# The feed-forward of one sequence and the attention of the next in one phase

## Chip, core and metric

One core of one Trainium2 chip runs the whole program. The metric is the device time of one execution in microseconds (us); smaller is better.

## What is computed

The input `x` has 8 sequences of 1024 tokens with 256 features, in float32. Each sequence passes four blocks, each with a layer norm before and after it and a residual sum. LN is a layer norm without scale.

```python
x = x + LN(attention(LN(x)))
x = x + LN(experts(LN(x)))
x = x + LN(mamba_both_ways(LN(x)))
x = x + LN(bitlinear(LN(x)))

def attention(x):
    Q, K, V = (heads_of(x @ W.T + b) for W, b in ((Wq, bq), (Wk, bk), (Wv, bv)))
    S = einsum('nqhd,nkhd->nhqk', Q, K) * scale
    O = einsum('nhql,nlhd->nqhd', softmax(S), V)
    return O.reshape(n, s, e) @ Wo.T + bo

def bitlinear(x):
    h = x @ (Wfc + low_rank).T
    return square(maximum(h, 0)) @ Wproj.T
```

`heads_of` makes 16 heads of 16 features of a token. The einsum of the scores runs over the heads of one token, so the scores are a 16x16 matrix for each token and not one over the sequence. The heads are then put together in another order (head first), so the last product needs the outputs of all tokens. Sequences don't touch each other.

## The kernel before

The program is written engine by engine. Semaphores between the five engines set the order, and each engine runs its own list in the order written. A `Phase` is a stretch of such lists that ends with a barrier of all engines, which also clears the semaphores of the phase. Before the loop over the sequences there is a phase that prepares the weights and one that loads `x` of the first sequence and normalizes it into `xnext`. Then each sequence has two phases.

The attention phase works by tiles of 128 tokens, eight in a sequence. TensorE transposes the normalized tokens (`xn_tensor`), projects a tile to queries, keys and values (`project`, L580 to L587, with the biases added by a matmul with ones), VectorE multiplies queries by keys (`products`, L677), TensorE sums the products over the 16 features by 16 matmuls with the identity (L603, the scores), VectorE takes the maximum and subtracts it (`maxima`, L688 and L693), ScalarE takes the exponential (L658), GpSimd multiplies by the values (`probs_v`, L536), and VectorE sums that (`outputs`, L697), takes the reciprocal of the softmax's sum (L719) and multiplies by it (L723). The reciprocals lie in PSUM:

```python
def recips(i):
    return bank(2 + i % 2)[:, 0:H]
```

VectorE's order in a tile is `products(i + 1)`, `maxima(i)`, `outputs(i - 1)`. The outputs of a tile go to `o_scr` in DRAM (L557). When all eight are there, they come back in the other order (L563), are transposed (L614), multiplied by Wo (L629), normalized and added to `x` (L729, L420, L440, L464).

The second phase holds the experts, the two mamba scans (L1192 the scan on VectorE, L1818 its inputs on GpSimd), and the feed-forward called bitlinear. In the list of TensorE the feed-forward stands at the end: `up(s)` (L1486) makes one of 16 steps (8 for each half of 512 tokens), ScalarE takes the maximum with 0 (L1692) and the square (L1701), and `bit_down(n)` (L1500) makes one of eight tiles of the result, which ScalarE copies to `ytok` (L1705). The order is: two up steps, the output product of the last mamba unit (L1357), six up steps, four down tiles, the transposes of the other half (L474), eight up steps, four down tiles. Beside it VectorE closes the mamba block for the first 512 tokens (L1218, L420, L448, L454, L440; GpSimd L430, L432 and L464), and normalizes `x` of the next sequence into `xnext`. At the end VectorE and GpSimd close the feed-forward (L420, L440, L464), SyncE stores the result, and the barrier follows.

SyncE issues the transfers in one list: the weights of the experts `wgT` and `wuT` at the start of the attention phase (L552, L553), `wdn` at the start of the next one, and the attention's weights and the next `x` at the start of the feed-forward.

Of the kernel before, what the change touches and what calls it, by code (L numbers as in the profile page):

```python
# [73 lines left out]
def build(nc, a, out):  # L74
    ctx = ExitStack()
    with ctx:
# [59 lines left out]
        prodS = [area((24 + 16 * i) * KB, D, H * H) for i in range(2)]  # L136
        prodO = [area((56 + 16 * i) * KB, H, D, H) for i in range(2)]
        qs, vs, Es = [[area((88 + 2 * n + i) * KB, D, H) for i in range(2)] for n in range(3)]
        brow = area(96 * KB, 3 * C, dt=BF16)[0:PARTS, :]
        xin = area(104 * KB, NT, C)  # L140
        xnext = area(56 * KB, NT, C)
        On = [area((124 + i) * KB, C) for i in range(2)]
# [42 lines left out]
        WpT = area(12 * KB, NF, C)  # L185
        r2 = [area(64 * KB, NF, CH), area(112 * KB, NF, CH)]
# [10 lines left out]


        x_out = ctx.enter_context(nc.semaphore("x_out"))
# [29 lines left out]
        with Phase(nc, "loaded spilt halved made parted scaled ternary bit_t bit_c low_mm low_ev comb_mm "  # L229
# [18 lines left out]
            def _(sp):  # L248
# [17 lines left out]
                sp.dma_start(brow_scr.rearrange("n (a c) -> a n c", a=1), brow16).then_inc(x_out, 16)  # L266
                sp.dma_start(sel_scr, sel16).then_inc(x_out, 16)
                sp.wait_ge(spilt, 32)
# [3 lines left out]
                sp.wait_ge(x_out, 16 * NCH)  # L272
# [140 lines left out]
        def ln_stats(dve, s, src, c, nth, made=None, before=None):  # L413


# [9 lines left out]
        def ln_rstd(pool, s, c, nth):  # L425

            aggr, rs_done = s[1:3]
            rs = rstd[:, c * CT:(c + 1) * CT]
# [5 lines left out]
        def ln_apply(dve, s, src, c, nth, dst=ytok):  # L434

            aggr, rs_done, centred, applied = s[1:5]
# [56 lines left out]
        with Phase(nc, "x_in0 x_in1" + CLOSE) as (block, sems):  # L493
            x_in0, x_in1, *cs = sems

            @block.sync
            def _(sp):
                load_x(sp, 0, (x_in0, x_in1))
                sp.wait_ge(x_in0, 16)
                sp.wait_ge(x_in1, 16)  # L500

            @block.vector
            def _(dve):
                for c, x_in in enumerate((x_in0, x_in1)):
                    dve.wait_ge(x_in, 16)
                    ln_stats(dve, cs, xin, c, c)
                for c in range(NCH):
                    ln_apply(dve, cs, xin, c, c, xnext)

            @block.gpsimd  # L510
            def _(pool):
                for c in range(NCH):
                    ln_rstd(pool, cs, c, c)


        for seq in range(NSEQ):

            with Phase(nc, "brow_in moe_in qk_mm v_mm q_ev v_ev qk_prod s_sum mx_made s_sub exp_done es_made "  # L520
                       "rs_made pv_prod pv_sum last_prod last_sum o_made o_out0 o_out1 an_in0 an_in1 an_in2 an_in3 an_t ant_ev "
                       "wo_mm wo_ev" + CLOSE, also=(x_out,)) as (block, sems):
                (brow_in, moe_in, qk_mm, v_mm, q_ev, v_ev, qk_prod, s_sum, mx_made, s_sub, exp_done, es_made,
                 rs_made, pv_prod, pv_sum, last_prod, last_sum, o_made, o_out0, o_out1, an_in0, an_in1, an_in2, an_in3, an_t, ant_ev,
                 wo_mm, wo_ev, *cs) = sems
                added, xn_ready = cs[5], cs[7]
# [1375 lines left out]
```

## Time and profile before

| | |
|---|---|
| time, median of 3 runs | 6943.76 us (6942.53 to 6958.48) |
| the profiled execution | 6943.87 us, its span 6942.6 us |
| mean granted TensorE clock | 0.928 of full speed |
| TensorE busy | 5725.2 us, 82% |
| VectorE busy | 5312.0 us, 77% |
| GpSimd busy | 4162.7 us, 60% |
| ScalarE busy | 3130.9 us, 45% |

The program has a long serial middle (the scans) and shorter stages around it, so shares over the span say little of one stage. The views used below are the busy time of the engines by stretches of time, the instructions of one engine in order of time, and the rows of one line. Times in them are from the start of the span. PE is TensorE, DVE VectorE, ACT ScalarE, POOL GpSimd, SPq the queue of SyncE. A float32 matmul is two instructions in the trace. The brackets at the end of a row tell how long the engine was idle before it and what released it.

### The profile page before, as it was taken

To read this page: it belongs to the slowest core of one execution; us is meant where nothing else is said; L and a number is where in the kernel's file an instruction comes from. 1 tells how busy PE (TensorE), PEld (TensorE's weight loads), DVE (VectorE), ACT (ScalarE), POOL (GpSimd) and SP (SyncE) were. 2 spreads that over 40 slices of the span, in tenths; PEclk is the share of its full clock that TensorE was granted. 3 is DMA by queue.
4 is the path that set the end of the run, shared out by engine and by line. 5 is a ranking of instruction groups with operands and counts; after the bars stand their busy time and mean duration, and the time that the engine had idled before them with its cause. 6 is when DMAs were issued, how large, how long until landed. Compare 5 with 4: busy or idle time off the path is not lost. (4 is left out here: it accounts for less than half of the span.)

```text
span 6942.6 us, 58760 instructions
## 1 busy us (share of the span) xinstructions
PE 5725.2 (82%) x18476; PEld 3300.7 (48%) x18476; DVE 5312.0 (77%) x6056; ACT 3130.9 (45%) x6566; POOL 4162.7 (60%) x2530
## 2 busy tenths in 40 slices
PE   5788797887888887878779787798877988778887
PEld 3444464443544445544455444554445544455444
DVE  5589964899648995499854998649986499764996
ACT  1157621675116751167512665127741277412773
POOL 2168841787408974188640886409864198542994
PEclk8899998999999998999989999899998999989999
DMA  2011110111101111011110111101111011110111
GB/s 89 19 35 48 44 47 18 40 47 45 44 16 44 50 52 37 16 43 45 50 37 16 43 46 49 37 16 46 47 49 43 7 50 46 46 43 13 47 47 46
DMA packets 245227, 278.34 MB, mean 40 GB/s; under 512 B 144906, under 2 KB 202162, under 8 KB 239028
## 3 DMA queue, kind: packets, MB, share of 16 engines
q1 hardware_dynamic: 244916, 274.59, 12.2%
q8 instruction: 147, 2.41, 0.1%
q14 instruction: 164, 1.34, 0.1%
HBM read 253.47 MB, written 21.07 MB: 40 GB/s over the span
## 5 line engine op out<-in xcount | busy, mean ns | idle before, releaser
L1818 POOL TENSOR_TENSOR wk<-wk 128x1024 f32<-128x1024 f32 x1024 | 2381.5, 2359 | 21.5 <-DVE wk L1202 12.7
L1192 DVE TENSOR_TENSOR_SCAN wk<-ps,wk 128x1024 f32<-128x1024 f32 x1024 | 2313.9, 2278 | 91.2 <-ACT ps L1678 58.8
L1391 PE MATMUL ps<-wk,ident 128*128 128x512 f32 x4096 | 2033.4, 624 | 24.7 <-DVE wk L1212 24.1
L1678 ACT ACTIVATE ps<-wk,Aneg 128x255 f32<-128x255 f32 x4096 | 1701.9, 462 | 705.2 <-DVE wk L1192 694.2
L430 POOL TENSOR_SCALAR rstd<-mv 128x4 f32<-128x4 f32 x146 | 38.2, 261 | 2026.1 <-DVE mv L423 2026.1
L1391 PEld LDWEIGHTS ps<-wk,ident 128*128 128x128 f32 x4096 | 750.7, 200 | 656.1 <-issue 609.6
L1202 DVE TENSOR_TENSOR wk<-wk,ps 128x1024 f32<-128x1024 f32 x800 | 957.8, 1197 | 11.0 <-issue 10.9
L536 POOL TENSOR_TENSOR wk<-wk 128x4096 f32<-128x4096 f32 x64 | 529.7, 8283 | 269.7 <-ACT wk L658 269.7
L1334 PE MATMUL ps<-xnp,inT 128*128 128x256 f32 (+1 forms) x2048 | 561.5, 400 | 82.7 <-ACT wk L1556 62.7
L1386 PE MATMUL ps<-wk,sel 112*128 112x256 bf16 x800 | 230.1, 288 | 479.3 <-DVE wk L1202 469.7
L1334 PEld LDWEIGHTS ps<-xnp,inT 128*128 128x128 f32 x2048 | 397.6, 199 | 331.1 <-issue 118.5
L1758 POOL TENSOR_TENSOR wk<-wk 128x1024 f32<-128x1024 f32 x224 | 521.1, 2361 | 3.2
L1053 DVE TENSOR_TENSOR wk<-wk,ps 128x512 f32<-128x512 f32 x192 | 131.4, 688 | 462.4 <-PE ps L1437 461.6
L603 PE MATMUL ps<-wk,ident 128*128 128x256 f32 x2048 | 459.1, 382 | 3.9 <-DVE wk L677 3.9
L1386 PEld LDWEIGHTS ps<-wk,sel 112*128 112x128 bf16 x800 | 77.6, 97 | 804.4 <-DVE wk L1202 755.5
L1175 DVE SCALAR_TENSOR_TENSOR wk<-ps,convw,wk 128x256 f32<-128x256 f32 x768 | 370.1, 483 | 69.0 <-ACT wk L1590 49.3
L603 PEld LDWEIGHTS ps<-wk,ident 128*128 128x128 f32 x2048 | 383.8, 190 | 63.5 <-DVE wk L677 7.1
L1431 PE MATMUL ps<-xnp,wk 128*128 128x512 f32 x768 | 397.6, 642 | 19.8 <-PEq L71 19.8
L1437 PE MATMUL ps<-xnp,wk 128*128 128x512 f32 x768 | 370.2, 604 | 0.0
L677 DVE TENSOR_TENSOR wk<-wk,ps 128x4096 f32<-128x4096 f32 x64 | 282.3, 4416 | 101.3 <-ACT wk L641 101.3
L1646 ACT ACTIVATE wk<-ps 128x512 f32<-128x512 f32 x192 | 114.7, 597 | 527.5 <-PE ps L1431 527.5
L1297 PE MATMUL ps<-wk 128*128 128x256 f32 x1536 | 346.1, 382 | 0.0
(183 smaller groups left out, 7101.9 us busy)
## 6 DMA issues: line engine op xcount, KB each, us to landing
wk<-bc_scr SPq DMA_DIRECT2D x312, 512.0 KB, 3.6
wk<-in_wgT SPq DMA_DIRECT2D x8, 1536.0 KB, 6.4
wk<-in_wuT SPq DMA_DIRECT2D x8, 1536.0 KB, 9.5
wk<-in_wdn SPq DMA_DIRECT2D x8, 1536.0 KB, 6.6
wk<-in_x SPq DMA_DIRECT2D x18, 512.0 KB, 4.6
o_scr<-wk SPq DMA_DIRECT2D x64, 128.0 KB, 3.0
wk<-o_scr SPq DMA_DIRECT2D x32, 256.0 KB, 3.5
wk<-wf_scr SPq DMA_DIRECT2D x8, 1024.0 KB, 4.8
```

Source lines behind the costliest of these rows:

```text
L536: return engine.tensor_tensor(prodO[i % 2][:, heads], Es[i % 2][:, heads].rearrange("p q (a k) -> p q a k", a=1).broadcast_to([P, n, D, H] ...
L603: mm = nc.tensor.matmul(bank(i % 2)[:, 0:H * H], ident[:], prodS[i % 2][:, d, :], start=(d == 0), stop=(d == D - 1))
L1175: V.scalar_tensor_tensor(out=o, in0=x[:, s:s + MC], scalar=convw[:, d, e, TAPS - 1 - j:TAPS - j], in1=o, op0=ALU.mult, op1=ALU.add)\
L1192: V.tensor_tensor_scan(h, in_time(d, flat(decay(m))), h, 0.0, ALU.mult, ALU.add).then_inc(scanned, 1)
L1202: V.tensor_tensor(hc[w % RC], hb[m % DS], col(c_row()).broadcast_to([P, NDI, MC]), ALU.mult)\
L1334: mm = nc.tensor.matmul(o, inT[:, d, k, row:row + P], xnp[:, k, x0:x0 + (XW if kind == X else MC)], start=(k == 0), stop=(k == KC - 1))
L1391: mm = nc.tensor.matmul(bank(j), ident[:], h[:, 2 * j:2 * j + 2, :] .rearrange("p e t -> p (e t)"), start=first, stop=last)
L1431: mm = nc.tensor.matmul(bank(s % 2), wgT[:, k, j * P:(j + 1) * P], xnT[:, k, c * CH:(c + 1) * CH], start=(k == 0), stop=(k == KC - 1))
L1437: mm = nc.tensor.matmul(bank(2 + s % 2), wuT[:, k, j * P:(j + 1) * P], xnT[:, k, c * CH:(c + 1) * CH], start=(k == 0), stop=(k == KC - 1))
L1678: nc.scalar.activation(decay(m)[:, e, rest(d)], dl[g % 2][:, e, rest(d)], ACT.Exp, scale=Aneg[:, d, e, n:n + 1]).then_inc(dA_done, 1)
L1758: nc.gpsimd.tensor_tensor(hb[n], hb[n], col(Bb[j % 2][:, i, :]).broadcast_to([P, NDI, MC]), ALU.mult).then_inc(pw, 1)
L1818: nc.gpsimd.tensor_tensor(hb[n], du[g % 2], col(Bb[j % 2][:, n % NB, :]) .broadcast_to([P, NDI, MC]), ALU.mult).then_inc(dbu, 1)
```

## The change

The first phase now holds the load of `x`, its norm and the whole first attention. After that each sequence has one phase: experts, mamba, and then the feed-forward together with the attention of the next sequence (`then` is true for all but the last). TensorE's list weaves the up steps and down tiles between the attention's tiles: the first eight up steps beside the first two projections, a down tile behind each of the scores 0 to 3, the second eight up steps behind the scores 4, 5 and 6, and the last four down tiles behind the scores 7.

The places in SBUF and PSUM are dealt out anew, so that both fit. In PSUM the scores have one bank where they had two, and the values one where they had two; the tokens of the next sequence are transposed tile by tile through bank 7 into `xnr`. The squares `r2` have one buffer where they had two. The reciprocals of the softmax's sums no longer lie in PSUM: they are written over the sums in SBUF (`es`). The loads of `x` move to the phase's start, those of `wgT` and `wuT` behind the heads' reload, that of `sel` to the next phase.

```diff
-        r2 = [area(64 * KB, NF, CH), area(112 * KB, NF, CH)]
+        r2 = area(104 * KB, NF, CH)
...
+            def s_slot():
+                return bank(0)[:, 0:H * H]
+
+            def v_slot():
+                return bank(1)[:, 0:C]
...
+            def x_slot():
+                return bank(7)[:, 0:KC * P]
...
-                def recips(i):
-
-                    return bank(2 + i % 2)[:, 0:H]
...
+                def transposed(i):
+
+                    pe.wait_ge(x_applied, i + 1)
+                    if i:
+                        pe.wait_ge(x_ev, i)
+                    for k in range(KC):
+                        mm = nc.tensor.transpose(x_slot()[:, k * P:(k + 1) * P], xnext[:, i, k * P:(k + 1) * P], ident[:])
+                    mm.then_inc(x_mm, 1)
...
+                def scores(i):
+
+                    pe.wait_ge(qk_prod, i + 1)
+                    if i:
+                        pe.wait_ge(s_sub, i)
...
-                        nc.vector.reciprocal(recips(i), es[:, i % 2, :]).then_inc(rs_made, 1)
+                    nc.vector.reciprocal(es[:, i % 2, :], es[:, i % 2, :]).then_inc(rs_made, 1)
...
-                        nc.vector.tensor_tensor(o, o, recips(i).rearrange("p (q a) -> p q a", a=1)
-                                                .broadcast_to([P, H, D]), ALU.mult).then_inc(o_made, 1)
+                    nc.vector.tensor_tensor(o, o, es[:, i % 2, :].rearrange("p (q a) -> p q a", a=1)
+                                            .broadcast_to([P, H, D]), ALU.mult).then_inc(o_made, 1)
...
-            UP_FIRST, DOWN_FIRST = 2, 4
...
+            UP_AT = {4: (8, 9, 10), 5: (11, 12, 13), 6: (14, 15)}
+            DOWN_AT = {0: (0,), 1: (1,), 2: (2,), 3: (3,), 7: (4, 5, 6, 7)}
+            XN_AT = 4
...
+                    for i in range(2, NT):
+                        if then:
+                            if i + 1 < NT:
+                                products(i + 1)
+                            maxima(i)
+                            outputs(i - 1)
+                        if i == 4:
+                            f_close(0, "stats")
+                        if i == 5:
+                            f_close(0, "apply")
+                    if then:
+                        outputs(NT - 1)
+                    f_close(1, "stats")
+                    f_close(1, "apply")
+                    if then:
+                        dve.wait_ge(f_added, NT)
+                        dve_close()
...
+                    for i in range(NT):
+                        if then:
+                            scores(i)
+                            if i + 2 < NT:
+                                transposed(i + 2)
+                        if i == XN_AT:
+                            pe.wait_ge(relu_done, NF)
+                            pe.wait_ge(f_ev, CT)
+                            xn_tensor(pe, mcs, 0, 5, (4, 5))
+                        for s in UP_AT.get(i, ()):
+                            up(s)
+                        for n in DOWN_AT.get(i, ()):
+                            bit_down(n)
+                        if then and i + 2 < NT:
+                            att_project(i + 2)
+                    if then:
+                        heads()
+                        pe_close()
...
+                    for i in range(NT):
+                        if then:
+                            if i + 2 < NT:
+                                x_evac(i + 2)
+                            exps(i)
+                            if i + 1 < NT:
+                                spread_v(i + 1)
+                        if i == XN_AT:
+                            xn_scalar(act, mcs, 0, 0, (4, 5))
+                        for s in UP_AT.get(i, ()):
+                            relu(s)
```

The first place is TensorE's list around tile 4 of the attention. Before, the second half of the feed-forward stands in one piece (L474 transposes, L1486 the eight up steps, L1500 the last four down tiles) ahead of the barrier:

```order
L1486 MATMUL ps<-xnp,wk 128x512 x4
L1357 MATMUL ps<-WcT,wk 128x256 x8
L1486 MATMUL ps<-xnp,wk 128x512 x12
L1500 MATMUL ps<-wk 128x256 x32
L474 MATMUL ps<-ident,ytok 128x128 x8
L1486 MATMUL ps<-xnp,wk 128x512 x16
L1500 MATMUL ps<-wk 128x256 x32
L68 UNCONDITIONAL_BRANCH
```

In the changed kernel (L608 the scores, L584 the transposes of a tile, L1670 a down tile, L1656 the up steps, L594 to L600 a projection, L477 the transposes of the other half), from the scores of tile 3 on:

```order
L608 MATMUL ps<-wk,ident 128x256 x16
L584 MATMUL ps<-ident,wk 128x128 x2
L1670 MATMUL ps<-wk 128x256 x8
L594 MATMUL ps<-wk 128x512 x2
L595 MATMUL ps<-wk,ones 128x512
L599 MATMUL ps<-wk 128x256 x2
L600 MATMUL ps<-wk,ones 128x256
L608 MATMUL ps<-wk,ident 128x256 x16
L584 MATMUL ps<-ident,wk 128x128 x2
L477 MATMUL ps<-ident,ytok 128x128 x8
L1656 MATMUL ps<-xnp,wk 128x512 x6
L594 MATMUL ps<-wk 128x512 x2
```

The feed-forward's steps now stand between the scores of one tile and the projection of a later one, and no barrier parts them.

The second place is VectorE's list for one tile. Before (L688 and L693 the maxima, L709 the softmax's sum, L697 the sum over keys, L719 the reciprocal, L723 the last product):

```order
L677 TENSOR_TENSOR wk<-wk,ps 128x4096
L688 TENSOR_REDUCE mx<-ps 128x16
L693 TENSOR_TENSOR wk<-ps,mx 128x256
L709 TENSOR_REDUCE es<-wk 128x16
L697 TENSOR_REDUCE wk<-wk 128x256
L719 RECIPROCAL ps<-es 128x16
L723 TENSOR_TENSOR wk<-wk,ps 128x256
```

and in the changed kernel:

```order
L700 TENSOR_TENSOR wk<-wk,ps 128x4096
L711 TENSOR_REDUCE mx<-ps 128x16
L716 TENSOR_TENSOR wk<-ps,mx 128x256
L734 TENSOR_REDUCE es<-wk 128x16
L720 TENSOR_REDUCE wk<-wk 128x256
L744 RECIPROCAL es<-es 128x16
L748 TENSOR_TENSOR wk<-wk,es 128x256
```

The order is the same, but the last product, which read one input from SBUF and one from PSUM, now reads both from SBUF.

The third place is ScalarE's list at tile 4 of the changed kernel (L649 the copy of the transposed tile, L669 the exponential, L663 the values, L486 the copies of the other half's transposes, L1883 and L1892 maximum and square):

```order
L649 COPY wk<-ps 128x256
L669 ACTIVATE wk<-wk 128x256
L663 COPY wk<-ps 128x256
L486 COPY xnp<-ps 128x512 x2
L1883 ACTIVATE wk<-ps 128x512 x2
```

The copies that the up step 8 waits for stand behind the exponential of tile 4; before there was no attention ahead of them.

## Rows read from the trace of the kernel before

**Rows 1.** Busy time by stretches: feed-forward; tile loop of the attention; its end.

```profile
core 0: us, PE busy (x) PEld busy (x) DVE busy (x) ACT busy (x) POOL busy (x), PEclk, DMA share, GB/s
877.00:948.00 71.00, 61.42 (x219) 40.32 (x217) 27.91 (x90) 21.91 (x42) 17.17 (x25) 1.00 0.15 52
...
970.00:1041.00 71.00, 70.51 (x289) 52.16 (x287) 63.02 (x44) 7.06 (x20) 58.83 (x7) 1.00 0.09 10
1041.00:1085.00 44.00, 13.38 (x56) 10.04 (x56) 28.11 (x56) 3.40 (x9) 17.11 (x16) 0.68 0.16 33
```

**Rows 2.** TensorE in order of time: start us, us, engine, line, op.

```profile
878.02 3.60 PE L1486 MATMUL ps<-xnp,wk 128*128 128x512 f32 x8
881.45 3.62 PE L1357 MATMUL ps<-WcT,wk 128*128 128x256 f32 x16
...
928.94 14.08 PE L1500 MATMUL ps<-wk 128*128 128x256 f32 x64 [1.72 <-ACT wk L1701]
951.05 1.94 PE L474 MATMUL ps<-ident,wk 128*128 128x128 f32 x8 [8.02 <-PEq L71]
954.25 3.65 PE L580 MATMUL ps<-wk,xnp 128*128 128x512 f32 x4 [1.26 <-ACT xnp L483]
...
1005.39 7.17 PE L603 MATMUL ps<-wk,ident 128*128 128x256 f32 x32
1012.40 1.88 PE L580 MATMUL ps<-wk,xnp 128*128 128x512 f32 x4
...
1015.80 7.17 PE L603 MATMUL ps<-wk,ident 128*128 128x256 f32 x32
...
1062.97 1.51 PE L614 MATMUL ps<-ident,wk 128*128 128x128 f32 x6 [21.93 <-DMA wk<-o_scr]
```

**Rows 3.** VectorE in order of time: one tile, and the end of the last.

```profile
991.85 0.41 DVE L688 TENSOR_REDUCE mx<-ps 128x16 f32<-128x256 f32 x1
...
992.97 4.41 DVE L697 TENSOR_REDUCE wk<-wk 128x256 f32<-128x4096 f32 x1
997.30 0.25 DVE L719 RECIPROCAL ps<-es 128x16 f32<-128x16 f32 x1
997.65 0.42 DVE L723 TENSOR_TENSOR wk<-wk,ps 128x256 f32<-128x256 f32 x1
997.99 4.42 DVE L677 TENSOR_TENSOR wk<-wk,ps 128x4096 f32<-128x4096 f32 x1
1002.32 0.42 DVE L688 TENSOR_REDUCE mx<-ps 128x16 f32<-128x256 f32 x1
...
1056.48 0.42 DVE L723 TENSOR_TENSOR wk<-wk,ps 128x256 f32<-128x256 f32 x1
```

**Rows 4.** GpSimd in order of time, in the same tile.

```profile
993.25 8.83 POOL L536 TENSOR_TENSOR wk<-wk 128x4096 f32<-128x4096 f32 x1 [1.63 <-ACT wk L658]
```

**Rows 5.** VectorE and GpSimd at once; the third row is line L440 (min/median/max ns).

```profile
827.91 4.66 POOL L1818 TENSOR_TENSOR wk<-wk 128x1024 f32<-128x1024 f32 x2
...
831.07 1.65 DVE L440 TENSOR_SCALAR ytok<-xt,mv,rstd 128x256 f32<-128x256 f32 x1
...
L440 DVE TENSOR_SCALAR ytok<-xt,mv,rstd x160: 401/410/2441, 228.4 to 6892.4; 128x256 f32<-128x256 f32 x160
...
887.55 1.67 DVE L448 SCALAR_TENSOR_TENSOR ytok<-ytok,mv,lnw 128x256 f32<-128x256 f32 x4
887.61 0.52 POOL L430 TENSOR_SCALAR rstd<-mv 128x4 f32<-128x4 f32 x1 [31.13 <-DVE mv L423]
...
892.85 0.23 POOL L430 TENSOR_SCALAR rstd<-mv 128x4 f32<-128x4 f32 x1 [3.52 <-DVE mv L423]
```

**Rows 6.** TensorE in the first attention: first scores and first heads.

```profile
110.66 7.17 PE L603 MATMUL ps<-wk,ident 128*128 128x256 f32 x32
...
209.66 1.51 PE L614 MATMUL ps<-ident,wk 128*128 128x128 f32 x6 [21.70 <-DMA wk<-o_scr]
```

**Rows 7.** DMA issues: times, KB each, us to landing.

```profile
wk<-in_wuT SPq DMA_DIRECT2D x8, 1536.0 KB, 9.5
```

More of the change, by code:

```diff
@@ L490, in load_x @@
                              .rearrange("i p c -> p i c")).then_inc(x_in[c], 16)
[L493 to L506, printed above, removed]
+        ATTENTION = " ".join((
+            "x_in0 x_in1 moe_in x_mm x_ev qk_mm v_mm q_ev v_ev qk_prod s_sum mx_made s_sub exp_done es_made "
+            "rs_made pv_prod pv_sum last_prod last_sum o_made o_out0 o_out1 an_in0 an_in1 an_in2 an_in3 an_t ant_ev "
+            "wo_mm wo_ev", closing("x_"), closing("a_")))
@@ L775, in build @@
+        for seq in range(NSEQ):
             STEPS = [(c, j) for js in (range(NE // 2, NJ), range(NE // 2)) for c in range(NCH) for j in js]
@@ L1269, in _, with f_close @@
                     finish(NU - 1)
+                    def f_close(n, what):
+                        c = 1 - n
+                        if what == "stats":
+                            ln_stats(dve, fcs, ytok, c, n, f_ev, n * CT)
+                        else:
+                            ln_apply(dve, fcs, ytok, c, n)
+                    if then:
+                        x_stats, x_apply, products, maxima, outputs, dve_close = dve_att(dve)
+                        x_stats(0)
+                        x_stats(1)
@@ L1282, in _ @@
[L1282 to L1284 removed]
+                    close_step(0, "stats0", 3, 1)
+                    if then:
+                        x_apply(0)
+                        x_apply(1)
+                    close_step(0, "apply0", 3, 1)
+                    close_step(0, "stats1", 3, 1)
+                    if then:
+                        products(0)
@@ new lines, in _ @@
+                    close_step(0, "apply1", 3, 1)
+                    if then:
+                        products(1)
+                        maxima(0)
+                    close_step(0, "stats2", 3, 1)
+                    if then:
+                        products(2)
+                        maxima(1)
+                        outputs(0)
+                    close_step(0, "apply2", 3, 1)
+                    for i in range(2, NT):
+                        if then:
+                            if i + 1 < NT:
+                                products(i + 1)
+                            maxima(i)
+                            outputs(i - 1)
+                        if i == 4:
+                            f_close(0, "stats")
+                        if i == 5:
+                            f_close(0, "apply")
@@ L1286, in _ @@
+                    if then:
+                        outputs(NT - 1)
+                    f_close(1, "stats")
+                    f_close(1, "apply")
+                    if then:
+                        dve.wait_ge(f_added, NT)
+                        dve_close()
                 @block.tensor
```

610 lines of the change are left out of this document (352 added, 258 removed).

## Prediction

> **What bounds the kernel now.** I first read the busy time by stretches [rows 1]. The feed-forward keeps TensorE busy for 61.4 of 71 us while VectorE does 27.9. The attention's loop keeps TensorE busy for 70.5 of 71 us, and VectorE for 63. So these two stages cannot simply lie over each other: both want TensorE. What can be saved is the time in which TensorE does nothing: at the end of the attention it works for 13.4 of 44 us [rows 1], and between the two phases it waits 8.0 us and then runs its next matmuls slowly (3.65 us for four that take 1.88 in the loop) [rows 2]. Then I read the instructions of TensorE in order, for prices [rows 2], then one tile of VectorE [rows 3] beside GpSimd [rows 4]. Times below are on the clock of the first sequence's end; the six other transitions look the same, and the last sequence has no attention behind it.
>
> **Prices.** TensorE [rows 2]: an up step 1.72 us (two from 878.02 to 881.45); the output product 3.5; a down tile 3.5 (14.08 for four); the scores of a tile 7.0 to the next instruction, 7.2 until VectorE has the sum; a projection 3.4 (1012.40 to 1015.80); the transposes of one tile 0.5 (half of the eight, and at full clock half of their 1.94); those of the other half 0.9. VectorE [rows 3]: a tile takes 10.47 us from one maximum to the next, of which the product is 4.33 and the rest, maxima and outputs, 6.14; the last product of the outputs starts 5.8 us after the maximum. GpSimd [rows 4]: it starts 1.40 us after the maximum and takes 8.83, so it ends 10.23 after it.
>
> **The edit with the open price: the reciprocals.** They move from PSUM to SBUF, and the last product of each tile then reads two SBUF inputs while GpSimd is in the middle of its 8.83 us. No row of before has this pair. The nearest: L440, which takes 0.40 us alone, took 1.65 when it met a pair of GpSimd products, and ended 0.15 us behind the end of that pair (832.57); its longest took 2.44, about one GpSimd instruction [rows 5]. L440 has only one SBUF tensor as input. A VectorE instruction with two, L448, was running when GpSimd's L430 began, and this took 0.52 us instead of 0.23 [rows 5]. So the bounds of the stall are 0 (the pair shares) and 10.23 - 5.8 = 4.4 us a tile (VectorE waits until GpSimd ends). I take 4.4, since both nearest rows show a wait for the whole instruction or something like it. The Trainium skill, page "SBUF — State Buffer", section "Who interferes with whom", says that a VectorE instruction with two SBUF inputs contends with a GpSimd instruction that reads SBUF, and that whoever came first holds the shared ports for its whole instruction. By that rule the stall is 4.4 us and the sum the one below; without it the sum is that of the first rival. The trace agrees for the other form of instruction; for this one no run here shows it.
>
> With the stall the last product ends 10.6 us after the maximum, the next product 4.33 later: VectorE's tile takes **14.9 us** instead of 10.47.
>
> **The sum for one transition.** TensorE starts the feed-forward at 878.0 as before. Ahead of the first scores stand eight up steps (13.7), the output product (3.5), two transposes and two projections (7.8): 903.0. VectorE's work ahead of that is six groups of four small instructions like L448 at about 1.7 us [rows 5] behind the output product (885) and one product of 4.4, so 900: TensorE decides. The scores of tile 0, transposes, a down tile, a projection, and the scores of tile 1 take 7.0 + 0.5 + 3.5 + 3.4 + 7.2, so the maximum of tile 1 (call it m1) stands at 924.5. From here VectorE decides: m2 = m1 + 10.6 + 1.4 (a closing step) + 4.3 = 940.8, m3 = 955.7, m4 = 970.6. TensorE's own tile is 14.4, so it just keeps up. At tile 4 the up step 8 waits for copies of ScalarE that stand behind the exponential of tile 4, 2.9 us after m4, so TensorE idles about 5 us, from 968.6 to 973.5. Then three up steps, a projection and the scores of tile 5 (5.2 + 3.4 + 7.2) give m5 = 989.3. I add 1 us for a lower clock behind that idle time (bounds: 0, and about 2, if four instructions take 3.65 for 1.88 twice over [rows 2]). m6 = m5 + 10.6 + 2.2 (a closing step) + 4.3 = 1007.4, m7 = m6 + 10.6 = 1018.0. Two outputs remain, 6.1 and, with half of the last product on VectorE itself, 7.8: 1032. The last four down tiles (13.8 behind the scores 7) are hidden by these. From the last product of the outputs to the first heads it took 6.1 us before (1056.90 to 1062.97) [rows 2, 3], so the heads start at 1038.2 instead of 1062.97: **24.8 us saved in each of seven transitions**, 173.6 in all.
>
> The first attention has no feed-forward to hide anything. It begins about 4.7 us earlier (no barrier behind the norm, so first scores at 106 instead of 110.66 [rows 6]), so m1 = 106 + 18.1 = 124.1, m7 = 124.1 + 6 x 14.9 = 213.5, last outputs 14.2 later, heads 6.1 later: 234 instead of 209.66 [rows 6]: **24 us lost**. The last sequence has one buffer of squares less, so its second half waits for a copy, and the final store lies before a barrier: 2 us lost.
>
> Edits at nothing: ScalarE's additional copies (0.4 each) fit its idle time, since it works for 7 of 71 us of the loop [rows 1]. SyncE's list: the next `x` now comes at the start of the phase, long before it is needed. The feed-forward's first store stands between the last two heads' stores, both long due. The second store and then `wgT` and `wuT` stand behind the heads' reload; the last lands 9.5 us after its issue [rows 7], and some 22 us of heads and norms follow (1062.97 to 1085 before). With that cover gone it would be up to 9.5 us a sequence. The closing of the feed-forward's second half (about 6.4 us behind 1032) ends before the first product with Wo. More semaphores to clear at a barrier: below 1 us, and one barrier less per sequence, which is in the sum.
>
> Sum against the profiled execution, which took 6943.87 us (median 6943.76, the same): 6943.87 - 173.6 + 24 + 2 = **6796 us**, 2.1% less.
>
> **The rivals.**
> 1. *No stall between VectorE and GpSimd.* Then TensorE's list decides throughout: from 903.0, eight scores, six transposes and projections, eight down tiles, eight up steps and 0.9 are 56 + 23.4 + 28 + 13.7 + 0.9 = 122, plus a wait of 1.5 at tile 4, so the last down tile ends at 1026 and the outputs with it; heads at 1032.3. That saves 30.6 x 7 = 214, the first attention saves 2: **6729 us**. For it: L448 was never seen waiting itself. Against it: L440's waits. Chance 0.21.
> 2. *ScalarE's single list holds TensorE up further* (copies, exponentials, maxima with 0 in strict order, with one bank for the values and one for the scores). If each of the tiles 1 to 6 lost about 1.7 us more, 10 us of each transition are gone: **6866 us**. Against it: ScalarE is nearly idle, and my schedule leaves 2 to 4 us between its copies and their readers. Chance 0.09.
> 3. *Slower: the clock.* If the mixed list, with its short waits, ran at the lower of the two clock levels (1.2 GHz instead of 2.4), as the four matmuls behind the barrier did, TensorE's 146 us of a transition would double: 146 - 25 = 121 us lost seven times, **about 7770 us**. It decides from the point at which 25 of the 146 us run at the low level. Against it: feed-forward and loop were granted 1.00 [rows 1], and no wait in the sum is longer than 5 us. Chance 0.04.
> 4. *No net effect:* a wait at the heads' reload or at the loads of the experts' weights eats what the weave saves, within 21 us (0.3% of the time, about what a measurement of this kernel can tell). Chance 0.04.
>
> **The numbers.** The forecast has 0.62; its own range is 6765 to 6830 (clock and ScalarE's order, up to 4 us a transition either way, the first attention 5). The range of 6720 to 6836 takes in rival 1 and leaves out 2, 3 and 4, 0.17. Faster: 0.62 + 0.21 + 0.09 = 0.92; same 0.04; slower 0.04.
>
> **What would show it.** In the profile of the changed kernel: the last product of a tile (L748) takes about 4.8 us instead of 0.42 and ends with GpSimd's product; at 0.42, rival 1. Maxima in the first attention come every 14.9 us. TensorE's granted clock stays near 1.00 in the mixed stretch. TensorE idles about 5 us ahead of the up step 8. The heads start 160 us after the first up step (185 before). If the maxima come in steps of over 16 us with L748 short, the cause is one I did not see.

## The result, and the profile after

The changed kernel takes **6770.6 us** (median of 4 runs, 6764.6 to 6772.7), the kernel before 6943.2 us beside it: a ratio of 0.975, 95% interval 0.973 to 0.977, so 2.5% faster. Forecast were 6796 us, in a range of 6720 to 6836. The profiled execution took 6764.61 us, its span 6762.8, which is 179.8 below the span of before.

| | before | after |
|---|---|---|
| span of the profiled execution | 6942.6 us | 6762.8 us |
| mean granted TensorE clock | 0.928 | 0.936 |
| TensorE busy | 5725.2 us | 5730.1 us |
| VectorE busy | 5312.0 us | 5500.6 us |
| GpSimd busy | 4162.7 us | 4159.8 us |

The same transition in TensorE's order of time (start us, us, engine, line, operation; in brackets the idle time before it and what ended it). The first up step stands at 900.84, which was 878.02 before [rows 2]:

```profile
900.84 3.60 PE L1656 MATMUL ps<-xnp,wk 128*128 128x512 f32 x8
...
925.43 7.07 PE L608 MATMUL ps<-wk,ident 128*128 128x256 f32 x32
...
981.66 7.17 PE L608 MATMUL ps<-wk,ident 128*128 128x256 f32 x32
988.67 0.38 PE L584 MATMUL ps<-ident,wk 128*128 128x128 f32 x2
988.89 1.04 PE L477 MATMUL ps<-ident,ytok 128*128 128x128 f32 x8
994.74 8.19 PE L1656 MATMUL ps<-xnp,wk 128*128 128x512 f32 x12 [4.82 <-ACT xnp L486]
...
1013.39 5.32 PE L1656 MATMUL ps<-xnp,wk 128*128 128x512 f32 x12
...
1039.30 13.98 PE L1670 MATMUL ps<-wk 128*128 128x256 f32 x64
1060.54 1.51 PE L617 MATMUL ps<-ident,wk 128*128 128x128 f32 x6 [7.26 <-DMA wk<-o_scr]
```

TensorE works without a gap from the first up step to 989.9, waits 4.82 us ahead of up step 8, and runs the twelve matmuls behind that wait in 8.19 us instead of the 5.32 of the next tile. The heads come 159.7 us behind the first up step; before it was 185.0.

VectorE in the same stretch: one tile, and the last products of the last two tiles.

```profile
962.66 0.41 DVE L711 TENSOR_REDUCE mx<-ps 128x16 f32<-128x256 f32 x1
...
963.78 4.41 DVE L720 TENSOR_REDUCE wk<-wk 128x256 f32<-128x4096 f32 x1
968.10 0.24 DVE L744 RECIPROCAL es<-es 128x16 f32<-128x16 f32 x1
968.45 4.68 DVE L748 TENSOR_TENSOR wk<-wk,es 128x256 f32<-128x256 f32 x1
973.06 4.41 DVE L700 TENSOR_TENSOR wk<-wk,ps 128x4096 f32<-128x4096 f32 x1
977.39 0.41 DVE L711 TENSOR_REDUCE mx<-ps 128x16 f32<-128x256 f32 x1
...
1046.46 0.43 DVE L748 TENSOR_TENSOR wk<-wk,es 128x256 f32<-128x256 f32 x1
...
1054.20 0.42 DVE L748 TENSOR_TENSOR wk<-wk,es 128x256 f32<-128x256 f32 x1
```

GpSimd in the same tile:

```profile
964.06 8.79 POOL L531 TENSOR_TENSOR wk<-wk 128x4096 f32<-128x4096 f32 x1 [7.23 <-ACT wk L669]
```

The last product (L748) started at 968.45 and ended at 973.13, and GpSimd's product ended at 972.85. It took 4.68 us where L723 took 0.42 [rows 3]. At 1046.46 GpSimd's last product had 0.12 us left, at 1054.20 none was running: there it takes 0.43 and 0.42 us, as before. The maxima come every 14.73 us.

Busy time by stretches, to set beside [rows 1]:

```profile
core 0: us, PE busy (x) PEld busy (x) DVE busy (x) ACT busy (x) POOL busy (x), PEclk, DMA share, GB/s
...
925.00:955.00 30.00, 30.00 (x129) 23.09 (x128) 18.63 (x18) 6.56 (x15) 17.48 (x5) 1.00 0.00 1
955.00:985.00 30.00, 30.00 (x130) 23.26 (x129) 29.72 (x19) 3.51 (x10) 16.84 (x3) 1.00 0.09 10
985.00:1015.00 30.00, 25.18 (x88) 16.21 (x87) 25.07 (x21) 6.29 (x14) 12.87 (x5) 0.89 0.08 9
1015.00:1061.00 46.00, 38.74 (x158) 29.18 (x157) 42.89 (x38) 8.86 (x19) 28.92 (x13) 0.97 0.20 37
1061.00:1086.00 25.00, 13.67 (x55) 9.83 (x54) 14.35 (x44) 4.06 (x10) 9.99 (x15) 0.70 0.44 164
```

TensorE is busy for the whole of the first two slices, VectorE for 18.6 of 30 us in the first and 29.7 in the second. The granted clock is 1.00 in both; it is 0.89 in the slice that holds the wait ahead of up step 8, and 0.97 in the one that holds the wait of 7.26 us ahead of the heads.

**Where the time went.** I cut each execution at two events that both kernels have: the first up step of a sequence and the first heads of an attention. That gives four parts, which add up to the span (us; each part is good to about 0.1):

| kernel | to the first heads | 7 transitions, up step to heads | 8 stretches, heads to next up step | end | span |
|---|---|---|---|---|---|
| before | 209.7 | 1300.1 | 5358.6 | 74.2 | 6942.6 |
| after | 230.7 | 1119.6 | 5336.0 | 76.5 | 6762.8 |
| difference | +21.0 | -180.5 | -22.6 | +2.3 | -179.8 |

Each row is one execution, and the executions of one kernel differ too: those of the kernel before took 6929.9 to 6958.5 us beside the changed kernel, and the medians differ by 172.6 us where these two executions differ by 179.3.

The transitions, the first attention and the end are terms of the prediction. The stretches of experts and scans are not: the work in them was not changed, only places in memory and loads, and they gained 22.6 us. A wait of VectorE shows where. At the output product of each scan unit (L1218 before) VectorE takes up what TensorE has summed. The line's waits in the kernel before, with sum and count (45.3 us of the first row are the one wait in each feed-forward, which is not in the stretches; the second is inside the scans):

```profile
  PE ps L1357: 49.3, 16
  PE ps L1361: 29.6, 18
```

and the same line, now L1352, in the kernel after:

```profile
  PE ps L1526: 26.6, 16
  PE ps L1530: 6.5, 4
```

The difference of the second rows, 23.1 us, is close to the 22.6 us that the stretches gained. One such place in the kernel before, TensorE's matmuls ahead of it:

```profile
3044.28 3.62 PE L1391 MATMUL ps<-wk,ident 128*128 128x512 f32 x4
3047.69 1.91 PE L1357 MATMUL ps<-WcT,wk 128*128 128x256 f32 x4
3049.40 0.92 PE L1361 MATMUL ps<-PxT,xnp 128*128 128x256 f32 x2
3050.15 1.03 PE L1357 MATMUL ps<-WcT,wk 128*128 128x256 f32 x4
```

VectorE's output product behind them:

```profile
3056.07 0.69 DVE L1218 TENSOR_TENSOR ytok<-ps,pb 128x512 f32<-128x512 f32 x1 [1.67 <-PE ps L1361]
```

and the same place on TensorE in a sequence of the kernel after:

```profile
1334.72 3.48 PE L1560 MATMUL ps<-wk,ident 128*128 128x512 f32 x4
1337.99 1.17 PE L1526 MATMUL ps<-WcT,wk 128*128 128x256 f32 x4
1339.00 0.59 PE L1530 MATMUL ps<-PxT,xnp 128*128 128x256 f32 x2
1339.43 1.03 PE L1526 MATMUL ps<-WcT,wk 128*128 128x256 f32 x4
```

Before, the granted clock was 0.51 of full speed from 3047.7 to 3050.1, so that four matmuls that take 1.03 us at full clock took 1.91, and VectorE then waited 1.67 us for the output product. After, the clock was 0.52 up to 1338.0 and 0.87 in the microsecond behind that, the four took 1.17 us, and VectorE did not wait. Whether that was chance or an effect of the change is what the last experiments ask.

### The profile page after: what moved, and what is told of

Same layout as the page of the kernel before. It is cut to its first block and busy times, and to the rows that moved or that the text cites. A ratio compares the mean times of both kernels' runs of the same rounds, so it can differ in the third digit from the quotient of the medians.

```text
span 6762.8 us, 58689 instructions
## 1 busy us (share of the span) xinstructions
PE 5730.1 (85%) x18476; PEld 3301.7 (49%) x18476; DVE 5500.6 (81%) x6032; ACT 3132.0 (46%) x6598; POOL 4159.8 (62%) x2526
## 5 line engine op out<-in xcount | busy, mean ns | idle before, releaser
L2030 POOL TENSOR_TENSOR wk<-wk 128x1024 f32<-128x1024 f32 x1024 | 2382.9, 2360 | 12.6 <-DVE wk L1336 3.5
L432 POOL TENSOR_SCALAR rstd<-mv 128x4 f32<-128x4 f32 x128 | 31.4, 245 | 1547.0 <-DVE mv L424 1547.0
L1336 DVE TENSOR_TENSOR wk<-wk,ps 128x1024 f32<-128x1024 f32 x800 | 957.4, 1197 | 11.0 <-issue 10.9
L608 PE MATMUL ps<-wk,ident 128*128 128x256 f32 x2048 | 463.2, 385 | 4.1 <-DVE wk L716 4.1
L608 PEld LDWEIGHTS ps<-wk,ident 128*128 128x128 f32 x2048 | 388.9, 192 | 68.5 <-issue 7.2
L1781 ACT ACTIVATE wk<-ps,convb,convw 128x256 f32<-128x256 f32 x224 | 126.5, 565 | 440.1 <-PE ps L1503 440.1
```

The source lines that it names most:

```text
L608: mm = nc.tensor.matmul(s_slot(), ident[:], prodS[i % 2][:, d, :], start=(d == 0), stop=(d == D - 1))
L1336: V.tensor_tensor(hc[w % RC], hb[m % DS], col(c_row()).broadcast_to([P, NDI, MC]), ALU.mult)\
L2030: nc.gpsimd.tensor_tensor(hb[n], du[g % 2], col(Bb[j % 2][:, n % NB, :]) .broadcast_to([P, NDI, MC]), ALU.mult).then_inc(dbu, 1)
```

## Experiments

Each kernel is timed beside runs of the kernel before on the same chip. Ratios are to those (0.975 is the changed kernel), with their 95% intervals. The kernel before took 6943.2 us beside the changed kernel and 6934.9, 6940.0 and 6945.0 us beside the three groups of experiments, so times of different groups can differ by some 10 us for that reason alone; the ratios tell. "Stretches" and "transitions" are the parts of the table above.

### The reciprocals alone, in the kernel before

```diff
-nc.vector.reciprocal(recips(i), es[:, i % 2, :])
+nc.vector.reciprocal(es[:, i % 2, :], es[:, i % 2, :])
-nc.vector.tensor_tensor(o, o, recips(i).rearrange(
+nc.vector.tensor_tensor(o, o, es[:, i % 2, :].rearrange(
```

(The sum of a tile also waits for the product of two tiles earlier, since the sums are now overwritten.)

> The kernel before with one edit: the reciprocals are written over the sums in SBUF, as the change does it, and nothing else. Theory A (VectorE waits for GpSimd's instruction): the last product takes about 4.7 us in six tiles of each attention, the maxima come every 14.7 us instead of 10.47, so 6 x 4.26 = 25.6 us are lost in each of eight attentions: 6943 + 205 = about 7148 us. Theory B (VectorE has 8 of 71 us free in the loop, and these take up a part): 8 x (25.6 - 8) = 141 us lost, about 7084 us. Theory C (no wait for GpSimd): 6943 us, within 0.3%.

Measured: 7129.6 us, ratio 1.0275 (1.0261 to 1.0289), that is 195 us more. The last product in this kernel (min/median/max in ns):

```profile
L725 DVE TENSOR_TENSOR wk<-wk,es x64: 424/4696/4728, 135.3 to 6374.3; 128x256 f32<-128x256 f32 x64
```

Theory A holds: 195 us of the 205 expected. The cut of the trace gives 23.8 us in the first attention and 22.4 in each of the seven transitions, where 25.6 were expected, and 5.3 in the stretches; so VectorE's 8 idle us took up about 3 of the 25.6. This one edit costs 2.8% where nothing else pays for it.

### Two ways to take the wait out of the changed kernel

The last product issued one product later, when GpSimd has ended:

```diff
                             products(i + 1)
+                            scaled(i - 2)
                             maxima(i)
                             outputs(i - 1)
```

> The changed kernel with one edit: the last product of a tile's outputs (two SBUF inputs) is issued one product later, at a time when GpSimd's product of the tile has ended (10.23 us behind the maximum; the last product would stand at about 10.1). Theory A (VectorE waits for GpSimd's whole instruction, and this wait sets the pace): the last product takes 0.42 us in all tiles, the maxima of the first attention come every 10.5 to 11 us instead of 14.73 (about 24 us saved there), and in a transition TensorE's list decides behind the second maximum, so that the heads start about 157 us behind the first up step instead of 159.7 (3 us saved seven times): about 6725 us against the changed kernel's 6770.6. Theory B (the stall is real, but in the transitions TensorE or ScalarE decides anyway): only the first attention gains, about 6747 us. Theory C (the last product is slow for its own form, not for GpSimd): it stays at 4.7 us and the time at 6770 us.

The reciprocals back in PSUM, with the order as in the change:

```diff
+def recips(i):
+    return bank(7)[:, KC * P + i % 2 * H:KC * P + (i % 2 + 1) * H]
...
+dve.wait_ge(x_ev, min(i + 4, NT))
-nc.vector.reciprocal(es[:, i % 2, :], es[:, i % 2, :])
+nc.vector.reciprocal(recips(i), es[:, i % 2, :])
...
+if i >= 4:
+    pe.wait_ge(o_made, i - 3)
```

> The changed kernel with the reciprocals back in PSUM, in the free half of the bank in which the tokens are transposed (with waits that keep the three engines out of that bank at the same time); the order of the work stays as in the change. Theory A (the two SBUF inputs make the wait): the last product takes about 0.42 us, as before the change, although GpSimd's product is running; the time is that of the kernel with the last product issued later, about 6725 us; the added waits cost less than 1 us a tile. Theory B (the wait comes from another part of the change, as the order of VectorE's list or GpSimd's start): it stays near 4.7 us, and the time near 6770 us.

Measured: **6721.4 us** (0.9686, 0.9673 to 0.9699) for the first, **6707.3 us** (0.9664, 0.9651 to 0.9677) for the second. In the first, VectorE in the first attention:

```profile
138.69 0.42 DVE L711 TENSOR_REDUCE mx<-ps 128x16 f32<-128x256 f32 x1 [0.91 <-PE ps L608]
...
144.31 4.36 DVE L700 TENSOR_TENSOR wk<-wk,ps 128x4096 f32<-128x4096 f32 x1
148.58 0.62 DVE L751 TENSOR_TENSOR wk<-wk,es 128x256 f32<-128x256 f32 x1
150.11 0.42 DVE L711 TENSOR_REDUCE mx<-ps 128x16 f32<-128x256 f32 x1 [0.91 <-PE ps L608]
```

and GpSimd beside it:

```profile
140.10 8.82 POOL L531 TENSOR_TENSOR wk<-wk 128x4096 f32<-128x4096 f32 x1 [2.60 <-ACT wk L669]
```

GpSimd ended at 148.92 and the product at 149.20: the same product that took 4.68 us now had 0.34 us left to wait, and waits those. Only the last product of tile 5, issued where no `products` is left to stand ahead of it, still takes 4.7 us. In the second kernel it starts in the middle of GpSimd's product, reads PSUM, and waits for nothing; the next instruction is L443, the applied norm, and it is this one that now waits until GpSimd ends (933.17 + 8.81 = 941.98):

```profile
937.57 0.42 DVE L754 TENSOR_TENSOR wk<-wk,ps 128x256 f32<-128x256 f32 x1
937.90 5.20 DVE L443 TENSOR_SCALAR ytok<-xt,mv,rstd 128x256 f32<-128x256 f32 x4
```

with GpSimd beside it:

```profile
933.17 8.81 POOL L534 TENSOR_TENSOR wk<-wk 128x4096 f32<-128x4096 f32 x1 [2.80 <-ACT wk L674]
```

The first of the four instructions ended at 942.13. The same four, where GpSimd had just ended, in the changed kernel:

```profile
957.04 1.37 DVE L443 TENSOR_SCALAR ytok<-xt,mv,rstd 128x256 f32<-128x256 f32 x4
```

Theory A holds for both kernels as to the wait. Its sum of 6725 us is met in part by luck, since three of its sizes were off. The first attention gained 15.9 and 18.1 us where 24 were expected: the maxima come every 11.42 us, not 10.5 to 11, because each now waits 0.9 us for TensorE's scores (rows above). The stretches lost 11.7 and 14.3 us that nobody had in the sum. And the transition was sized wrongly: 3 us each expected, 6.2 and 7.3 gained. With the wait gone TensorE's list decides, and its gap ahead of up step 8 and the slow matmuls behind it shrink too (kernel with the reciprocals in PSUM):

```profile
976.63 5.42 PE L1662 MATMUL ps<-xnp,wk 128*128 128x512 f32 x12 [1.57 <-ACT xnp L486]
```

against 4.82 us and 8.19 us after: 3.25 + 2.77 = 6.0 us.

### ScalarE's order at tile 4

```diff
+                        if i == XN_AT:
+                            xn_scalar(act, mcs, 0, 0, (4, 5))
                         exps(i)
                         if i + 1 < NT:
                             spread_v(i + 1)
-                        if i == XN_AT:
-                            xn_scalar(act, mcs, 0, 0, (4, 5))
```

> The changed kernel with one edit in ScalarE's list: the two copies that up step 8 needs stand ahead of the exponential of tile 4 instead of behind it. Theory A (TensorE's idle time of 4.8 us ahead of up step 8, and the slow matmuls behind it, 8.19 us for twelve that take 5.32 at the next tile, delay the maximum of tile 5 and all that follows): TensorE idles about 1.5 us there, VectorE's own list then sets the maximum of tile 5 about 4.9 us earlier, the heads start 155 us behind the first up step instead of 159.7: 7 x 4.9 = 34 us, about 6736 us against 6770.6. Theory B (the chain to the heads runs through VectorE alone, and TensorE's idle time is its slack): within 5 us of 6770.

Measured: 6756.7 us (0.9742, 0.9729 to 0.9756). The gap at up step 8:

```profile
993.85 5.42 PE L1656 MATMUL ps<-xnp,wk 128*128 128x512 f32 x12 [1.16 <-ACT xnp L486]
```

The transitions fell by 35.8 us (154.8 each; 155 and 34 us expected), so theory A holds for the path. The time does not follow: 0.9742 is not to be told from the changed kernel's 0.975, because the stretches, which this edit doesn't touch, rose from 5336.0 to 5364.4. All five runs, 6753.5 to 6768.3, lie above the 6736 expected, so this loss is not one execution's alone.

Both edits together:

> The kernel with the reciprocals in PSUM (6707 us) plus ScalarE's two copies ahead of the exponential of tile 4. Theory A (in the transition only TensorE's list is left, 139.5 us of work from the first up step with one gap of 1.57 us ahead of up step 8): the gap falls to about 1 us, the heads start 152 us behind the first up step instead of 152.5, some 4 us in all: 6703 us, not to be told from 6707. Theory B (the gain of the other order, 4.9 us a transition in the changed kernel, is independent of the stall): 34 us, 6673 us.

Measured: 6728.2 us (0.9697, 0.9684 to 0.9710), more than the 6707.3 without the second edit. The transitions gained 3.3 us of the 4 expected (1068.3 to 1065.0), so the two gains overlap, as theory A says. The stretches rose by 24, to 5374.4: twice now an improvement of the transitions has been lost in code that it doesn't touch.

### Is the time of the stretches the change's?

First, everything later by one product in the first attention (`products(0, prodO[1])` ahead of `products(0)`), in the changed kernel and in the kernel before:

> The changed kernel with one product more in the first attention (computed once more into a place that nobody reads yet), so that all that follows comes 4.4 us later. Nothing of the experts and scans is touched. Theory A (in the stretch from the heads to the next first up step the time depends on where TensorE's clock happens to fall, and so on when the stretch begins): the eight stretches, 5336.0 us in the changed kernel, sum to another value, by 5 to 25 us, and the total is not 4.4 us above. Theory B (the 22.7 us that these stretches gained are an effect of the change itself): they stay within 3 us of 5336, total 6775 us.

> The kernel before with one product more in the first attention alone, so that all that follows comes 4.4 us later. Theory A (the clock's place sets the time of the stretch from the heads to the next first up step): the eight stretches, 5358.6 us in the kernel before, sum to another value, by 5 to 25 us either way, as the kernels with the same code there gave 5336 to 5364. Theory B (they belong to the kernel): within 3 us of 5358.6, and the total is 4.4 us above the kernel before.

Measured: 6773.2 us in the changed kernel (0.9761, 0.9748 to 0.9774), the stretches 5340.6 in all; 6958.1 us in the kernel before (1.0026, 1.0016 to 1.0036), the stretches 5362.6. The first heads came 6.1 and 7.1 us later, not 4.4. Neither sum moved by 5 us, so theory A in the form that I wrote down falls; but neither stayed within 3. The single stretches of the kernel before did move: the first from 668.4 to 673.9, the fourth from 673.4 to 666.8. So the time of a stretch is no property of the kernel's code there, but this test didn't settle the sum. Nor do single traces show all of it: by its median the kernel before with the product is 18.1 us above the runs beside it (6940.0), and its 11 runs spread from 6941.6 to 6969.7, while the two traces differ by 12.6 us (7.1 ahead of the first heads, 1.7 in the transitions, 3.9 in the stretches).

The second test aims at the wait itself: VectorE takes up the output product of a unit one state (about 3.5 us) later.

```diff
-OUT_PE, OUT_DVE = {3: (0, 0), 4: (0, 1), 5: (1, 0), 6: (1, 1)}, 8
+OUT_PE, OUT_DVE = {3: (0, 0), 4: (0, 1), 5: (1, 0), 6: (1, 1)}, 9
```

> The kernel with the reciprocals in PSUM and the copies first (6728 us, its eight stretches of experts and scans 5374.4 us in all, with 40.7 us in 25 waits of VectorE for the output product of the unit before, 1.6 us each) with one edit in the scans: VectorE takes up that output product one state later (about 3.5 us). Theory A (the stretches differ between kernels by these waits alone, which come up where TensorE's clock is low just ahead of them): the waits are gone, the stretches sum to 5334 to 5340 us, the total falls by 35 to 40 us to about 6690. Theory B (TensorE needs the bank of that output product for its next work, and now waits itself for as long; or the time is lost elsewhere): the stretches stay above 5360 us, 6728 us.

> The same edit alone in the kernel before (VectorE takes up the output product of a unit one state later); there the waits for it were 29.6 us in 18. Theory A (what the stretches of experts and scans gained with the change, 22.7 us, were these waits, which have nothing to do with the change): the stretches fall from 5358.6 to about 5330 us and the kernel from 6940 to about 6912. Theory B (the gain there belongs to the change, as the barrier that is gone or the moved loads): about 5358 and 6940 us.

> The same edit alone in the changed kernel, where these waits were 6.5 us in 4. Theory A: it has nearly nothing to gain, the stretches go from 5336.0 to about 5330 us, and the time from 6770.6 to about 6764; the two kernels, before and changed, with this edit then differ by their transitions, the first attention and the end alone, -180.5 + 21 + 2.3 = -157 us. Theory B: the edit gains as much here as in the kernel before (some 28 us), so that it is another thing than those waits.

The waits of that line in the kernel with both edits:

```profile
  PE ps L1536: 40.7, 25
  PE ps L1532: 25.6, 15
```

and with this edit added:

```profile
  PE ps L1532: 23.2, 8
```

| kernel | waits, second row | stretches | time, ratio |
|---|---|---|---|
| after | 6.5 | 5336.0 | 6770.6 |
| after, product later (shift) | 10.9 | 5340.6 | 6773.2 |
| reciprocals in PSUM | 14.5 | 5350.3 | 6707.3 |
| last product later | 24.2 | 5347.8 | 6721.4 |
| PSUM, copies first, last up steps behind (below) | 25.6 | 5364.4 | 6718.9 |
| before, product later (shift) | 26.4 | 5362.6 | 6958.1 |
| before | 29.6 | 5358.6 | 6943.2 |
| before, reciprocals in SBUF | 35.6 | 5364.0 | 7129.6 |
| copies first | 39.1 | 5364.4 | 6756.7 |
| PSUM and copies first | 40.7 | 5374.4 | 6728.2 |
| the same, taken up later | 0 | 5340.2 | 6702.5, 0.966 (0.9646 to 0.9673) |
| before, taken up later | 0 | 5345.0 | 6933.3, 0.9985 (0.9976 to 0.9994) |
| after, taken up later | 0 | 5339.2 | 6763.5, 0.9742 (0.9729 to 0.9756) |

Theory A holds in the kernel with many waits: 34.2 us less in the stretches (34 to 40 expected), though the median fell by 25.7 us and not by 35 to 40. In the kernel before it gained 13.6 of the 28.6 expected, so about half of the difference sits elsewhere or came up at another place; the changed kernel had nothing to gain and gained nothing there (+3.2). Its 6763.5 us agree with the 6764 expected by luck: what it gained, it gained in the transitions (5.2 us) and the first attention (2.1). Nor do the waits give all of the difference between kernels: with 24.2 us of them the stretches took 5347.8 us, with 25.6 they took 5364.4. With the edit in both, the stretches of before and after differ by 5.8 us instead of 22.6 (the two kernels by 169.8, not 157). As far as one trace of each kernel shows, the gain there is mostly these waits, and they come and go in code that no edit touched. What decides in which kernel the clock falls at a bad moment was not found.

### All together

The last two up steps behind the last scores:

```diff
-UP_AT = {4: (8, 9, 10), 5: (11, 12, 13), 6: (14, 15)}
+UP_AT = {4: (8, 9, 10), 5: (11, 12, 13), 7: (14, 15)}
```

> The kernel with the reciprocals in PSUM and the copies first, and with the up steps 14 and 15 behind the last scores instead of ahead of them. Theory A (TensorE's list is the bound ahead of the last scores, and behind them VectorE's 13.9 us of outputs and 6.1 us of store and reload, beside 14 us of TensorE's work): the last scores come 3.4 us earlier and the heads 149 us behind the first up step; the first tile with Wo then waits up to 0.8 us for the feed-forward's sum, so 2.6 to 3.4 us seven times, 18 to 24 us, about 6683 us. Theory B (the closing of the feed-forward, which ends with the down tiles as before, holds the first tile with Wo by all that is gained): 6703 us, nothing gained.

Measured: 6718.9 us (0.9687, 0.9674 to 0.9700). The transitions are 151.6 us, 0.5 less than without the edit, not 3, and the two ratios (0.9687 and 0.9697) are not to be told apart: of the gain of theory A nearly nothing came. VectorE's L443, here in the first closing of the feed-forward, stands beside GpSimd's product (four instructions that take 2.19 us alone):

```profile
994.06 6.03 DVE L443 TENSOR_SCALAR ytok<-ytok,mv,rstd 128x256 f32<-128x256 f32 x4
```

and TensorE then waits twice, for the last tile's product and for the last squares, which have no cover left:

```profile
1005.36 7.14 PE L613 MATMUL ps<-wk,ident 128*128 128x256 f32 x32 [1.71 <-DVE wk L721]
...
1017.67 14.08 PE L1676 MATMUL ps<-wk 128*128 128x256 f32 x64 [1.72 <-ACT wk L1898]
```

All of these, and the first closing of the feed-forward moved:

```diff
                             products(i + 1)
+                        if i == 5:
+                            f_close(0, "apply")
                             maxima(i)
                             outputs(i - 1)
-                        if i == 5:
-                            f_close(0, "apply")
```

> All together, to see whether it beats the others: reciprocals in PSUM, copies first, the up steps 14 and 15 behind the last scores, the output product taken up one state later, and the first closing of the feed-forward moved between the product of tile 6 and the maximum of tile 5, where no product of GpSimd is running (beside one, its four instructions took 6.03 us instead of 2.19 and held the product of tile 7, for which TensorE waited 1.7 us). Theory A (each of these is on the path): against the kernel without the last two (6719 us) 25 us less in the stretches and 7 x 1.7 = 12 us less in the transitions, about 6682 us. Theory B (the waits move on to the next place): 6719 us.

Measured: **6696.0 us** (0.9645, 0.9632 to 0.9658), the fastest of all; 1.1% below the changed kernel, and not to be told from the 6702.5 of the kernel above it in the last table. The transitions gained 0.5 us each, not 1.7: L443 no longer waits in that closing, but TensorE still waits 1.06 and 1.72 us at the two places. So theory B holds for that edit, and the gain against 6718.9 is for the most part the stretches' (5346.4 against 5364.4: 17.9 of the 23.2 us between the two traces).

## Why the prediction was right, point by point

- **The stall** (4.4 us a tile by the bound from [rows 3, 4]): right. 4.68 us instead of 0.42; it is caused by the second SBUF input together with GpSimd's instruction, as the kernels with the input in PSUM, and with the product behind GpSimd's end, show. The Trainium skill, page "SBUF — State Buffer", section "Who interferes with whom", says that whoever came first holds the shared ports for its whole instruction; the traces agree (the product ends 0.28 us behind GpSimd's in the changed kernel and in the one with the product issued later, and with one input in PSUM it takes 0.42 us).
- **VectorE's tile of 14.9 us**: 14.73, in the first attention too.
- **The schedule of a transition.** With the 22.8 us by which this transition comes later, forecast and measured: first scores 925.8 and 925.43; maximum of tile 4 993.4 and 992.13; of tile 7 1040.8 and 1040.68; heads 1061.0 and 1060.54. Eight up steps, two projections and the rest were priced from single rows, and these durations held at a clock of 1.00.
- **TensorE's wait ahead of up step 8**: 4.82 us where 5 were forecast, and its price on the path, together with the slow matmuls behind it, is 5.1 us a transition, as the copies-first kernel shows. The allowance of 1 us for the clock behind it was too small: 8.19 us against 5.42 is 2.8 us. That the maximum of tile 5 still came only 0.3 us late (1013.38; forecast 989.3 + 1 + 22.8 = 1013.1, the allowance of 1 us is in the next sum) is luck: up step 8 began 1.6 us earlier than forecast (994.74 against 973.5 + 22.8 = 996.3).
- **24.8 us a transition**: 25.8. The first transition saved 25.3; four others of the kernel before took 186 to 187 us instead of 185.0, which one transition read in detail couldn't show. No run takes the weave itself apart, say by lifting the barrier alone; that the gain is the weave's rests on this schedule and on the waits that shrank (TensorE's 8.02 us behind the barrier and 21.93 ahead of the heads [rows 2], against 4.82 and 7.26).
- **The first attention, 24 us lost**: 21.0. The term was mis-sized at "m7 = 124.1 + 6 x 14.9": the last of the six steps has no product in it and takes 10.40 us, as I had reckoned for the transitions. Against that, the first of them started 2.6 us late (126.69 instead of 124.1): the first scores came at 108.05, not 106, since the norm of `x` was applied 1.9 us later than before (97.97 against 96.05).
- **The end, 2 us lost**: 2.3.
- **Edits at nothing**: right as far as the trace shows. Behind the heads and norms TensorE's first step of the experts waits for the barrier alone, 2.68 us against 2.67 before, though `wuT` now lands 11.0 us after its issue (9.5 [rows 7]).
- **What was missing** is the stretches. The sum took them to be unchanged; they gave 22.6 us. Against the profiled execution (6764.6) the sum of 6796 missed by 31.4 us: 22.6 here, 6.9 in the transitions, 3.0 in the first attention, 0.3 the other way at the end (these make 32.2, as the spans differ by 0.5 us more than the times and the sum is rounded). Without this part the time would be about 6793 us, so the range would have held it as well; but the range came with no view of this part.
- **Rivals.** No stall (6729): the wait was there; with it taken out the kernel takes 6707 to 6721. ScalarE's list (6866): no wait of TensorE for it ahead of the one at tile 4. The clock (7770; its own terms, 7 x 121 us on 6943.87, make 7791): 1.00 in the mixed list but for the slices with TensorE's two waits (0.89 and 0.97). No net effect: nothing waits at the reload longer than forecast.

## What to carry to other kernels

Price a woven schedule from single rows, event by event on one clock, and write down who decides at each event; that gave the 159.7 us of a transition as 160 here. A buffer that moves from PSUM to SBUF can change who an instruction waits for: look for GpSimd instructions that run at that moment, and move either the operand or the instruction. And cut the spans of two kernels at common events before a gain is put down to an edit: stretches of the same code differed by up to 38 us (5336 to 5374) among the traces of these kernels, as much as most edits here gained, and whole runs of one kernel by up to 29 us. Where such a difference matters, cut several executions and not one.

## What was unexpected

- L443, with one SBUF tensor as input and a mean and a factor of each token, waits for GpSimd too: 5.20 us for four that take 1.37 alone, and 6.03 for four that take 2.19. The same page of the Trainium skill, in the same section, names this kind (`tensor_scalar`) among those that can take the shared ports; the rows agree. In the kernel with the reciprocals in PSUM, L754, with one input in SBUF and one in PSUM, took 0.42 us beside GpSimd as alone; L725, a sum over SBUF, took 4.41 us beside it, where the same sum in two halves, behind GpSimd's end, took 4.60.
- A low clock of TensorE for a few matmuls, for which VectorE doesn't wait in one sequence, costs it 1.67 us at a time in another: four times in the fourth sequence of the kernel before, 6.7 us of a stretch of 673.
- With a shorter transition the rest of the kernel can come out longer: copies first saved 36 us there and lost 28 us in the stretches of experts and scans. That the one causes the other is not shown.
